# Second layer's edges: query rows issued first in each turn, and the product of queries and keys in five pieces

## The chip, the cores and the metric

The kernel runs on one core of a Trainium2 chip. The metric is device time in microseconds (us) of one execution, and the median of the runs counts. In the profile PE is TensorE, PEld its weight loads, DVE is VectorE, ACT is ScalarE, POOL is GpSimd and SP is SyncE, which here only issues transfers.

## The reference

Four layers work on 6250 nodes of 256 features and 100,000 edges, each added to the nodes after a layer norm: a graph attention layer, a feed-forward layer on chosen nodes, a second graph layer, and a feed-forward layer with four experts routed by a third attention. The change is in the second graph layer. Cut to what it does for the edges:

```
q, k, v = projections of the nodes, 4 heads of 32
e = (edge_attr @ W_edge.T) @ We.T                # per edge, 128 wide
alpha = sum over a head of  q[dst] * (k[src] + e)
expa = exp(alpha - segment_max(alpha, dst)[dst])
out = segment_sum((v[src] + e) * expa / segment_sum(expa, dst)[dst], dst)
```

## The kernel before

The edges are sorted by destination and laid out as 128 lanes of 782 columns, so that a lane holds 782 edges in a row. `attend_edges`, called by `l1_gnn`, walks the columns in T = 46 turns of BC = 17 columns. One turn t needs three inputs:

- Edge attributes, loaded by SP into one of two buffers `ea` (L1541), then turned by PE (L1587), copied by ACT (L1616) and multiplied by a weight on PE (L1599) into PSUM, in five groups of at most four columns. The load for turn t waits until PE has turned the edges of turn t-2 (the counter `ea_used`).
- Keys and values of the source nodes, gathered by POOL into one of three buffers `kv` (L1573): one indirect transfer of 128 rows for a column, 17 in a turn. Of a buffer that was used before, POOL waits for a third at a time (`freed`, raised by DVE at L1745).
- Query rows, loaded by SP into one of two buffers `qd` (L1546). Only the first edge of a segment has its row there, and DVE carries it to the next columns (`carry_query`, L1671). The load for turn t waits for `q_used`.

DVE's program for a turn has two halves. `score(t)` adds the edge embedding to keys and values (L1682, five groups, one operand in PSUM), multiplies queries and keys in one instruction over 17 columns (L1685), reduces over a head (L1686), and takes running maxima (L1692, L1693) and differences (L1698, L1699). `sum_up(t)` starts at L1714 and then, column by column, adds up the weighted values (L1726) with a `carry_query` of turn t+2 between each two; both instructions read two operands in SBUF, and waits stand between them. Before L1714 it waits until the query rows of turn t+2 have landed. ACT takes the exponentials and scales the values (L1645), with the copies L1616 for turn t+2 in between.

The order is written out by hand: DVE runs score(t+1) and then sum_up(t); SP issues, in iteration t, the edges of turn t+4, the query rows of turn t+2, and, when sum_up(t) is done, the store of its sums (L1561). All of SP's transfers stand in one queue, so that what waits there holds what is behind it. `Links` is a counter that DVE raises and waits for itself: `mark` raises it, `settle` waits for all that is marked, `link` does both.

Of the kernel before, what the change touches and what calls it, by code (L numbers as in the profile page):

```python
# [7 lines left out]
ALU = mybir.AluOpType  # L8
# [115 lines left out]
def flat(t, w):  # L124

    return t[:].rearrange("p a b -> p (a b)")
# [1367 lines left out]
def attend_edges(nc, g, s, wedge, keep, reset, qfirst, kvtable, sums, last):  # L1494
# [6 lines left out]
    T = C // BC  # L1501
# [3 lines left out]
    groups = [range(k, min(k + GC, BC)) for k in range(0, BC, GC)]  # L1505
# [3 lines left out]
    qd = [s.sb(f"qd{h}", [P, BC, MSG]) for h in range(2)]  # L1509
# [22 lines left out]
    def cols(t):  # L1532
        return slice(t * BC, (t + 1) * BC)

    with s.block() as block:
        @block.sync
        def _(sp):
            def load_edges(t):
                if t >= 2:
                    sp.wait_ge(ea_used, t - 1)  # L1540
                sp.dma_start(ea[t % 2][:], rows[:, cols(t), :]).then_inc(ea_got[t % 2], 16)  # L1541

            def load_queries(t):
                if t >= 2:
                    sp.wait_ge(q_used, t - 1)
                sp.dma_start(qd[t % 2][:], qrows[:, cols(t), :]).then_inc(q_got[t % 2], 16)  # L1546

            for t in range(2):
                load_edges(t)
            for t in range(2):  # L1550
                load_queries(t)
            for t in range(2, 4):
                load_edges(t)
            for t in range(T):
                if t + 4 < T:
                    load_edges(t + 4)
                if t + 2 < T:
                    load_queries(t + 2)
                sp.wait_ge(done, t + 1)
                sp.wait_ge(peaked, t + 1)  # L1560
                sp.dma_start(out[:, cols(t), :], ob[t % 2][:]).then_inc(stored[t % 2], 16)  # L1561
            for h in range(2):
                sp.wait_ge(stored[h], 16 * (T // 2))
# [100 lines left out]
        @block.vector  # L1664
        def _(v):
            ln = Links(v, dve)

            def carry_query(t, k):
                before = qd[t % 2][:, k - 1, :] if k else qd[1 - t % 2][:, BC - 1, :]
                col = t * BC + k  # L1670
                return v.scalar_tensor_tensor(out=qd[t % 2][:, k, :], in0=before, scalar=keep[:, col:col + 1],  # L1671
                                              in1=qd[t % 2][:, k, :], op0=ALU.mult, op1=ALU.add)

            def score(t):
                h = t % 2
                keys = kv[t % KV][:, :, 0:MSG]
                v.wait_ge(got[t % KV], 16 * BC * (t // KV + 1))
                for gi, cs in enumerate(groups):
                    part = kv[t % KV][:, cs[0]:cs[0] + len(cs), 0:2 * MSG].rearrange("p c (z m) -> p c z m", z=2)
                    e = pe_[gi][:, 0:len(cs) * P].rearrange("p (c o m) -> p c o m", o=1, m=P).to_broadcast([P, len(cs), 2, P])  # L1680
                    v.wait_ge(e_ready, t * NG + gi + 1)
                    v.tensor_tensor(part, part, e, ALU.add).then_inc(e_read, 1)  # L1682
                v.wait_ge(e_read, (t + 1) * NG)
                ln.settle()
                ln.link(v.tensor_tensor(keys, qd[h][:], keys, ALU.mult))  # L1685
                ln.mark(v.tensor_reduce(sc[:, :, 1:].rearrange("p h c -> p c h"),  # L1686
                                        keys.rearrange("p c (h d) -> p c h d", h=HEADS), AX.X, ALU.add))
                ln.link(v.tensor_copy(sc[:, :, 0:1], mb[1 - h][:, :, BC:B1]))
                v.wait_ge(mapped, 2 * (t + 1))
                if t >= 2:  # L1690
                    v.wait_ge(peaked, t - 1)
                ln.link(v.tensor_tensor_scan(flat(mb[h], HB), flat(fresh[h], HB), flat(sc, HB), 0.0, ALU.add, ALU.max))  # L1692
                ln.link(v.tensor_tensor_scan(flat(top, HB)[:, ::-1], flat(until[h], HB)[:, ::-1], flat(mb[h], HB)[:, ::-1], 0.0,  # L1693
                                             ALU.add, ALU.max))
                if t >= 2:
                    v.wait_ge(weighed, t - 1)
                    v.wait_ge(done, t - 1)
                ln.mark(v.tensor_tensor(wd[h][:, :, 1:], sc[:, :, 1:], top[:, :, 1:], ALU.subtract))  # L1698
                v.scalar_tensor_tensor(out=wd[h][:, :, 0:1], in0=mb[h][:, :, 0:1], scalar=reset[:, t * BC:t * BC + 1],  # L1699
                                       in1=top[:, :, 1:2], op0=ALU.add, op1=ALU.subtract).then_inc(scored, 1)  # L1700

            def sum_up(t):
                h = t % 2
                more = t + 2 < T
                if t >= 2:
                    v.wait_ge(stored[h], 16 * (t // 2))
                if more:
                    v.wait_ge(q_got[h], 16 * ((t + 2) // 2 + 1))
                v.wait_ge(weighed, t + 1)
                if t:  # L1710
                    v.wait_ge(done, t)
                ln.settle()
                before = ob[1 - h][:, BC - 1, :]
                ln.mark(v.tensor_tensor(dc[:, 0:MSG].rearrange("p (h d) -> p h d", h=HEADS),  # L1714
                                        before[:, 0:MSG].rearrange("p (h d) -> p h d", h=HEADS),
                                        wd[h][:, :, 0:1].to_broadcast([P, HEADS, OUTC]), ALU.mult))
                ln.mark(v.tensor_tensor(dc[:, MSG:S], before[:, MSG:S], wd[h][:, :, 0:1].rearrange("p h o -> p (h o)"), ALU.mult))
                ln.settle()
                for k in range(BC):
                    v.wait_ge(scaled, t * BC + k + 1)  # L1720
                    to, add = ob[h][:, k, 0:S], kv[t % KV][:, k, MSG:]
                    if k == 0:
                        ins = v.tensor_tensor(to, dc[:], add, ALU.add)
                    else:
                        col = t * BC + k
                        ins = v.scalar_tensor_tensor(out=to, in0=before, scalar=keep[:, col:col + 1], in1=add,  # L1726
                                                     op0=ALU.mult, op1=ALU.add)
                    before = to
                    carried = ln.n
                    if k < BC - 1:  # L1730
                        ln.mark(ins)
                    else:
                        ins.then_inc(done, 1)
                    summed = ln.n
                    if more:
                        ln.settle(carried)
                        if k == 1:
                            v.sem_inc(q_used, 1)
                        ln.mark(carry_query(t + 2, k))
                    if k < BC - 1:  # L1740
                        ln.settle(summed)
                    else:
                        v.wait_ge(done, t + 1)
                    if k + 1 in cut:
                        v.sem_inc(freed, 1)  # L1745

            for h in range(2):
                ln.mark(v.memset(fresh[h][:], -BIG))
                ln.mark(v.memset(until[h][:], -BIG))
            ln.mark(v.memset(mb[1][:], 0.0))  # L1750
            ln.mark(v.memset(ob[1][:, BC - 1, :], 0.0))
            v.wait_ge(q_got[0], 16)
            v.wait_ge(q_got[1], 16)
            ln.settle()
            v.sem_inc(cleared, 1)
            for k in range(1, BC):
                ln.link(carry_query(0, k))
            for k in range(BC):
                ln.link(carry_query(1, k))
            v.sem_inc(q_used, 1)  # L1760
            score(0)
            for t in range(T):
                if t + 1 < T:
                    score(t + 1)
                sum_up(t)
            v.wait_ge(done, T)
            v.wait_ge(peaked, T)
            v.tensor_copy(last[:], ob[(T - 1) % 2][:, BC - 1, :]).then_inc(lastd, 1)
            v.wait_ge(lastd, 1)
# [706 lines left out]
```

## Time and profile before

| | before |
|---|---|
| median of 3 runs | 5634.76 us (5630.25 to 5640.84) |
| profiled execution, own time | 5637.05 us |
| its span, first to last instruction | 5635.0 us |
| busy in the span: PE, DVE, ACT, POOL | 39%, 56%, 30%, 54% |
| stage of the second layer's edges, first to last gather | 2212.9 to 3434.3 us |
| gathers of that stage (L1573), 782 | 875.5 us busy, mean 1120 ns |

No engine is busy most of the whole span, since the stages have different limits. The change touches one stage, a fifth of the time, and is to be read from there. In a row of a timeline, the first number is the start in us from the span's start, the second the time from the first instruction's start to the last one's end, and what stands in brackets is how long the engine was idle before and what ended it. "xN" means N instructions merged into a row.

### The profile page before, as it was taken

How to read it: one execution, taken by the hardware profiler on the slowest of the kernel's cores; microseconds unless marked ns; L12 is line 12 of the kernel's file. 1: busy time of each engine (PE TensorE's matmuls, PEld its weight loads, DVE VectorE, ACT ScalarE, POOL GpSimd, SP SyncE). 2: the span in 40 equal slices, each digit the busy share in tenths (PEclk: the TensorE clock that was granted, in tenths of full speed). 3: DMA queues.
4: the chain of work that ended last, by engine and by line, in shares of the span. 5: the costliest groups of instructions: out<-in, count | busy, mean ns of one | idle time of the engine just before them, and what ended most of it. 6: DMA issues, size and time to landing. Idle time of an engine off the chain costs nothing. (4 is left out here: it accounts for less than half of the span.)

```text
span 5635.0 us, 48325 instructions
## 1 busy us (share of the span) xinstructions
PE 2181.8 (39%) x8512; PEld 1628.3 (29%) x8512; DVE 3144.0 (56%) x9492; ACT 1697.0 (30%) x5507; POOL 3039.4 (54%) x3013
## 2 busy tenths in 40 slices
PE   0400000003319987455445542310456665556400
PEld 0300000002217754333333331110445544445300
DVE  4466777777892246777777777685322222222217
ACT  1133333331003311666666664102122212222100
POOL 3477777775000005777777774203377777777750
PEclk9755555556659998555555555655578887878755
DMA  2478888884008004555555552000312222222215
GB/s 79 98 271 304 300 291 299 302 304 135 23 5 364 0 20 141 179 194 189 193 183 194 187 194 100 21 0 27 69 30 40 43 40 38 40 38 40 35 49 195
DMA packets 248261, 740.58 MB, mean 131 GB/s; under 512 B 85474, under 2 KB 140556, under 8 KB 218412
## 3 DMA queue, kind: packets, MB, share of 16 engines
q1 hardware_dynamic: 111596, 487.98, 23.5%
q0 software_dynamic: 121760, 237.55, 16.0%
q10 hardware_dynamic: 14752, 13.51, 0.8%
q14 instruction: 119, 0.97, 0.1%
q8 instruction: 34, 0.56, 0.0%
HBM read 459.94 MB, written 278.91 MB: 131 GB/s over the span
## 5 line engine op out<-in xcount | busy, mean ns | idle before, releaser
L1971 POOL DMA_INDIRECT x1l_ge<-rtable,x1e_src x1024 | 978.7, 956 | 333.2 <-issue 311.4
L1573 POOL DMA_INDIRECT g1e_kv<-kvtable,g_src x782 | 875.5, 1120 | 353.2 <-issue 225.4
L950 POOL DMA_INDIRECT g0e_zg<-ztable,g_src x782 | 771.7, 987 | 265.8 <-issue 243.4
L1645 ACT ACTIVATE g1e_kv<-g1e_kv 128x32 f32<-128x32 f32 x3128 | 689.7, 314 | 0.0
L1599 PE MATMUL g1e_pe<-g_wedge,g1e_eat 64*128 64x128 f32 x1564 | 415.0, 440 | 604.4 <-DVE g1e_kv L1682 582.6
L1599 PEld LDWEIGHTS g1e_pe<-g_wedge,g1e_eat 64*128 64x128 f32 x1564 | 350.3, 324 | 688.8 <-issue 680.4
L761 PE MATMUL car_pr<-car_diag,g_ones 128*128 128x128 f32 x24 | 9.5, 501 | 1234.5 <-DVE car_diag L716 1234.5
L2106 PE MATMUL x1l_ph<-x1l_xt,x1r_w 128*128 128x320 f32 x1280 | 382.8, 459 | 230.6 <-ACT x1l_ht L2150 230.0
L997 DVE SCALAR_TENSOR_TENSOR g0e_ob<-g0e_ob,g0e_wd,g0e_zg 128x256 f32<-128x256 f32 x782 | 381.4, 488 | 71.0 <-ACT g0e_zg L1020 12.4
L2116 PE MATMUL x1l_py<-x1r_w,x1l_ht 128*128 128x256 f32 x1600 | 368.8, 392 | 25.6 <-DVE x1l_yb L2022 25.6
L618 POOL DMA_INDIRECT qfirst<-g1p_q,qs_ai x50 | 49.1, 982 | 603.9 <-DVE qkv_out L1797 603.9
L761 PEld LDWEIGHTS car_pr<-car_diag,g_ones 128*128 128x128 f32 x24 | 6.0, 310 | 1238.2 <-DVE car_diag L716 1238.2
L2106 PEld LDWEIGHTS x1l_ph<-x1l_xt,x1r_w 128*128 128x128 f32 x1280 | 257.8, 203 | 347.7 <-ACT x1l_ht L2150 240.2
L2022 DVE TENSOR_TENSOR x1l_yb<-x1l_py,x1r_b 128x256 f32<-128x256 f32 x200 | 84.7, 424 | 472.9 <-PE x1l_py L2116 472.8
L2116 PEld LDWEIGHTS x1l_py<-x1r_w,x1l_ht 128*128 128x128 f32 x1600 | 316.4, 198 | 74.6 <-DVE x1l_yb L2022 26.0
L1020 ACT ACTIVATE g0e_zg<-g0e_zg,g0e_wd 128x256 f32<-128x256 f32 x782 | 316.9, 494 | 3.5
L970 DVE CUSTOM_DVE_ANT_0 g0e_ea<-g0e_ea,g0e_wew 128x256 f32<-128x256 f32 x782 | 275.7, 417 | 8.9 <-DMA g0e_ea<-in_edge_attr 7.3
L1671 DVE SCALAR_TENSOR_TENSOR g1e_qd<-g1e_qd,g1e_keep 128x128 f32<-128x128 f32 x781 | 268.6, 344 | 13.0 <-DMA g1e_qd<-qfirst 11.8
L555 POOL DMA_INDIRECT seg_rows<-keys,seg_gi x100 | 94.6, 946 | 327.7 <-DVE seg_gi L531 297.9
L2029 DVE TENSOR_TENSOR x1l_sc<-x1l_ge,x1e_adst 128x128 f32<-128x128 f32 x32 | 12.3, 384 | 461.3 <-DMA x1l_ge<-rtable,x1e_src 461.3
L1726 DVE SCALAR_TENSOR_TENSOR g1e_ob<-g1e_ob,g1e_keep,g1e_kv 128x132 f32<-128x132 f32 x736 | 256.1, 348 | 2.5 <-ACT g1e_kv L1645 0.8
L1616 ACT ACTIVATE g1e_eat<-g1e_pt 64x512 f32<-64x512 f32 (+1 forms) x230 | 119.3, 519 | 433.2 <-PE g1e_pt L1587 433.1
(431 smaller groups left out, 4953.1 us busy)
## 6 DMA issues: line engine op xcount, KB each, us to landing
gat_sums<-g0e_ob SPq DMA_DIRECT2D x46, 2193.0 KB, 8.3
g0e_ea<-in_edge_attr SPq DMA_DIRECT2D x46, 2176.0 KB, 13.9
msg_sums<-g1e_ob SPq DMA_DIRECT2D x46, 1156.0 KB, 4.5
qfirst<-f_zero SPq DMA_DIRECT2D x46, 1088.0 KB, 27.0
g1e_qd<-qfirst SPq DMA_DIRECT2D x46, 1088.0 KB, 7.2
expert_outputs<-x1l_yb SPq DMA_DIRECT2D x40, 640.0 KB, 3.0
x1g_y<-expert_outputs SPq DMA_DIRECT2D x10, 2560.0 KB, 9.6
g1e_ea<-in_edge_attr SPq DMA_DIRECT2D x46, 544.0 KB, 4.0
```

What stands on the lines that cost most here:

```text
L950: pool.indirect_dma_start(zg[h][:, k, :], None, ztable, bass.IndirectOffsetOnAxis(ap=g.src[:, col:col + 1], axis=0)).then_inc(z_got[h], 16)
L970: ins = v.tensor_tensor_reduce(ea[h][:, k, :], ea[h][:, k, :], wew[:], 1.0, 0.0, ALU.mult, ALU.add, ew[:, k:k + 1])
L997: ins = v.scalar_tensor_tensor(out=ob[h][:, k, 0:D], in0=before[:, 0:D], scalar=wd[h][:, 0, k:k + 1], in1=zg[h][:, k, 0:D], op0=ALU.mult, ...
L1020: act.activation(zg[h][:, k, 0:D], zg[h][:, k, 0:D], ACT.Copy, scale=wd[h][:, 1, k:k + 1]).then_inc(scaled[h], 1)
L1573: pool.indirect_dma_start(kv[t % KV][:, k, 0:2 * MSG], None, kvtable, bass.IndirectOffsetOnAxis(ap=g.src[:, col:col + 1], axis=0)).then_in ...
L1599: ins = pe.matmul(pe_[gi][:, z * P:(z + 1) * P], eat[n % 2][:, z * P:(z + 1) * P], wedge[:], start=True, stop=True)
L1645: ins = act.activation(vv, vv, ACT.Copy, scale=kv[t % KV][:, k, 2 * MSG + a:2 * MSG + a + 1])
L1671: return v.scalar_tensor_tensor(out=qd[t % 2][:, k, :], in0=before, scalar=keep[:, col:col + 1], in1=qd[t % 2][:, k, :], op0=ALU.mult, op1 ...
L1726: ins = v.scalar_tensor_tensor(out=to, in0=before, scalar=keep[:, col:col + 1], in1=add, op0=ALU.mult, op1=ALU.add)
L1971: pool.indirect_dma_start(ge[k][:, c, :], None, table, bass.IndirectOffsetOnAxis(ap=src[:, col:col + 1], axis=0)).then_inc(got[k], 16)
L2106: ins = pe.matmul(ph[u % 4][:, 0:hw], w1[:, k, ch * P:(ch + 1) * P], xt[:, k, z * hw:(z + 1) * hw], start=(k == 0), stop=(k == 1))
L2116: ins = pe.matmul(py[n % 2][:, 0:D], ht[q % 2][:, c, j * P:(j + 1) * P], w2[:, q * HC + c, :], start=(c == 0), stop=(c == HC - 1))
```

## The change

Three edits. SP issues the query rows of turn t+3 first in iteration t, ahead of the edges of turn t+4 (before: the rows of turn t+2, behind them); the rows of turn 2 get a place of their own ahead of the loop. DVE raises `q_used` for the first time after score(0), not before it, since that load now stands ahead of the wait that used to cover score(0). And the product of queries and keys is five instructions, over the same groups of 4, 4, 4, 4 and 1 columns as the additions, with no wait between them; the reduction waits for all five.

```diff
-                if t + 2 < T:
-                    load_queries(t + 2)
...
+            load_queries(2)
             for t in range(T):
+                if t + 3 < T:
+                    load_queries(t + 3)
                 if t + 4 < T:
                     load_edges(t + 4)
                 sp.wait_ge(done, t + 1)
...
-                ln.link(v.tensor_tensor(keys, qd[h][:], keys, ALU.mult))
+                for cs in groups:
+                    few = slice(cs[0], cs[0] + len(cs))
+                    ln.mark(v.tensor_tensor(keys[:, few, :], qd[h][:, few, :], keys[:, few, :], ALU.mult))
+                ln.settle()
...
+            score(0)
             v.sem_inc(q_used, 1)
-            score(0)
```

On SP, at the start of the stage, before; `g1e_ea` are the buffers of edge attributes, `g1e_qd` those of query rows, `msg_sums` takes the sums, and the number is that of the buffer:

```order
L1541 DMA g1e_ea0<-in_edge_attr_64 128x1088
L1546 DMA g1e_qd0<-qfirst 128x2176
L1561 DMA msg_sums<-g1e_ob0 128x2312
L1541 DMA g1e_ea1<-in_edge_attr_64 128x1088
L1546 DMA g1e_qd1<-qfirst 128x2176
```

The same queue after the change, from the rows of turn 2 on:

```order
L1546 DMA g1e_qd0<-qfirst 128x2176
L1546 DMA g1e_qd1<-qfirst 128x2176
L1541 DMA g1e_ea0<-in_edge_attr_64 128x1088
L1562 DMA msg_sums<-g1e_ob0 128x2312
L1546 DMA g1e_qd0<-qfirst 128x2176
```

Before, these are the edges of turn 4, the query rows of turn 2, the store of turn 0, the edges of turn 5 and the rows of turn 3; after, the query rows of turns 2 and 3, the edges of turn 4, the store of turn 0 and the query rows of turn 4. The rows have moved ahead of the edges, and ahead of the store they are those of one turn later.

On DVE, in a score, before:

```order
L1682 TENSOR_TENSOR g1e_kv1<-g1e_kv1,g1e_pe3 128x4x256
L1682 TENSOR_TENSOR g1e_kv1<-g1e_kv1,g1e_pe4 128x256
L1685 TENSOR_TENSOR g1e_kv1<-g1e_qd0,g1e_kv1 128x17x128
L1686 TENSOR_REDUCE g1e_sc<-g1e_kv1 128x17x4
L1688 COPY g1e_sc<-g1e_mb1 128x4
```

and after, with the names not told apart by buffer:

```order
L1688 TENSOR_TENSOR g1e_kv<-g1e_qd,g1e_kv 128x4x128 x4
L1688 TENSOR_TENSOR g1e_kv<-g1e_qd,g1e_kv 128x128
L1690 TENSOR_REDUCE g1e_sc<-g1e_kv 128x17x4
L1692 COPY g1e_sc<-g1e_mb 128x4
L1696 SCALAR_TENSOR_TENSOR g1e_mb<-g1e_fresh,g1e_sc 128x72
```

One multiplication over 17 columns has become four over 4 columns and one over 1; what follows it is the same.

## Rows read from the trace of the kernel before

**Rows 1.** Waits from 2240 to 3445 us: engine line <- releaser: us, times, longest.

```profile
DVE g1e_dc L1714 <- DMA g1e_qd<-qfirst: 271.8, 42, 7.7
POOL g1e_kv L1573 <- DVEq L1745: 121.4, 41, 4.4
```

**Rows 2.** Timeline of SP's queue, in the middle of the stage.

```profile
2807.46 0.33 SPq L1541 DMA_DIRECT2D g1e_ea<-in_edge_attr  x1
2807.83 0.43 SPq L1546 DMA_DIRECT2D g1e_qd<-qfirst  x1
...
2824.28 0.33 SPq L1561 DMA_DIRECT2D msg_sums<-g1e_ob  x1
```

**Rows 3.** Timeline of DVE, same stretch: start of a sum_up, then the next score.

```profile
2815.09 0.29 DVE L1714 TENSOR_TENSOR g1e_dc<-g1e_ob,g1e_wd 128x128 f32<-128x128 f32 x1 [6.43 <-DMA g1e_qd<-qfirst]
...
2824.47 4.94 DVE L1682 TENSOR_TENSOR g1e_kv<-g1e_kv,g1e_pe 128x1024 f32<-128x1024 f32 x5
...
2829.45 2.42 DVE L1685 TENSOR_TENSOR g1e_kv<-g1e_qd,g1e_kv 128x2176 f32<-128x2176 f32 x1
...
2841.76 0.31 DVE L1714 TENSOR_TENSOR g1e_dc<-g1e_ob,g1e_wd 128x128 f32<-128x128 f32 x1 [6.23 <-DMA g1e_qd<-qfirst]
```

**Rows 4.** Timeline of PE: the edges loaded at 2807.46 are first turned.

```profile
2836.49 1.06 PE L1587 MATMUL g1e_pt<-g_ident,g1e_ea 128*64 128x128 f32 x4
```

**Rows 5.** Timeline of POOL, same stretch: first and second gather of a turn, ninth, next first.

```profile
2818.76 1.02 POOL L1573 DMA_INDIRECT g1e_kv<-kvtable,g_src  x1 [2.94 <-DVEq L1745]
2820.09 2.61 POOL L1573 DMA_INDIRECT g1e_kv<-kvtable,g_src  x1 [0.30 <-issue]
...
2830.65 2.04 POOL L1573 DMA_INDIRECT g1e_kv<-kvtable,g_src  x1 [0.30 <-issue]
...
2845.45 1.02 POOL L1573 DMA_INDIRECT g1e_kv<-kvtable,g_src  x1 [2.75 <-DVEq L1745]
```

**Rows 6.** All gathers of the stage: the page's group, then the line's durations.

```profile
L1573 POOL DMA_INDIRECT g1e_kv<-kvtable,g_src x782 | 875.5, 1120 | 353.2 <-issue 225.4
...
L1573 POOL DMA_INDIRECT g1e_kv<-kvtable,g_src x782: 942/946/2940, 2212.9 to 3434.3; - x196
```

**Rows 7.** The last turns: SP's queue without an edge load, then DVE's timeline.

```profile
3390.27 0.43 SPq L1546 DMA_DIRECT2D g1e_qd<-qfirst  x1
...
3401.14 0.29 DVE L1714 TENSOR_TENSOR g1e_dc<-g1e_ob,g1e_wd 128x128 f32<-128x128 f32 x1
...
3411.44 4.94 DVE L1682 TENSOR_TENSOR g1e_kv<-g1e_kv,g1e_pe 128x1024 f32<-128x1024 f32 x5 [0.84 <-DMA g1e_kv<-kvtable,g_src]
...
3437.73 4.94 DVE L1682 TENSOR_TENSOR g1e_kv<-g1e_kv,g1e_pe 128x1024 f32<-128x1024 f32 x5 [5.80 <-DMA g1e_kv<-kvtable,g_src]
```

**Rows 8.** POOL's gathers there: during two sum_ups (groups: busy, mean ns), then single ones.

```profile
L1573 POOL DMA_INDIRECT g1e_kv<-kvtable,g_src x6 | 7.5, 1256 | 1.8 <-issue 1.8
...
L1573 POOL DMA_INDIRECT g1e_kv<-kvtable,g_src x6 | 7.5, 1250 | 1.8 <-issue 1.8
...
3408.54 1.02 POOL L1573 DMA_INDIRECT g1e_kv<-kvtable,g_src  x1 [0.30 <-issue]
...
3416.72 2.94 POOL L1573 DMA_INDIRECT g1e_kv<-kvtable,g_src  x1 [0.30 <-issue]
```

**Rows 9.** Last layer: four multiplications with no wait between (L2051), and gathers begun meanwhile.

```profile
4261.52 0.87 DVE L2051 TENSOR_TENSOR x1l_ge<-x1l_ge,x1l_wd 128x128 f32<-128x128 f32 x4
...
4261.97 1.24 POOL L1971 DMA_INDIRECT x1l_ge<-rtable,x1e_src  x1 [0.30 <-issue]
...
5348.72 0.87 DVE L2051 TENSOR_TENSOR x1l_ge<-x1l_ge,x1l_wd 128x128 f32<-128x128 f32 x4
...
5348.99 1.41 POOL L1971 DMA_INDIRECT x1l_ge<-rtable,x1e_src  x1 [0.30 <-issue]
```

**Rows 10.** First layer: products of two operands, each with an accumulator read behind it.

```profile
276.27 0.42 DVE L970 CUSTOM_DVE_ANT_0 g0e_ea<-g0e_ea,g0e_wew 128x256 f32<-128x256 f32 x1
...
276.43 1.08 POOL L950 DMA_INDIRECT g0e_zg<-ztable,g_src  x1 [0.30 <-issue]
```

## The prediction

> **What bounds the kernel now.** I read the waits of the stage first, then the queues that end them, then POOL. DVE's largest wait in the stage is for query rows: 271.8 us in 42 turns, nearly 6.5 a turn [rows 1]. The timeline shows why. SP issues the edges of a turn at 2807.46 and the query rows right behind, at 2807.83 [rows 2]; the edges wait for PE, and PE turns those of the turn needed only in the middle of a score, since its PSUM banks come free with the additions of that score. So the rows land some 7 us later, when DVE has finished the score and idled 6.43 us; in the next turn it is 6.23 us [rows 3]. They could have been asked for a whole half turn earlier.
>
> The second wait to look at is POOL's: 121.4 us in 41 turns for the release of a buffer by sum_up [rows 1]. A turn lasts 2845.45 - 2818.76 = 26.7 us from one such wait to the next [rows 5]. In it POOL works nearly all the time: 17 gathers of 0.946 us (the median [rows 6]) with 0.305 us of issue between (225.4 us over 740 gaps [rows 6]) are 17 x 1.251 = 21.3 us, and some gathers take 2.61 and 2.04 us instead [rows 5]. For the whole stage: from 2212.9 to 3434.3 + 0.9 are 1222.3 us, the floor is 782 x 1.251 = 978 us, so 244 us lie above it. Of these 875.5 - 782 x 0.946 = 136 us are gathers that took longer [rows 6], and 121.4 less the 0.305 of each gap, 109 us, are the wait for buffers.
>
> DVE without its wait would need 11.06 us for a score (2841.76 - 6.23 - 2824.47 [rows 3]) and 9.46 for a sum_up (3411.44 - 0.84 - 3401.14 [rows 7]): 20.5 us. That is under POOL's floor. So whoever removes the wait for query rows meets POOL next, and not 6.4 us a turn but the distance to POOL's own turn is to be had.
>
> **The change part by part.** *Query rows first.* The load of turn t+3 now waits for `q_used` alone, which sum_up(t) raises in its second column, about 1 us after L1714. It is needed at the next L1714, a turn later, and lands in about 7 us: the wait of 6.4 us goes whole. This is seen in the trace itself: for the last turns there are no more edges to load, the rows are issued at once behind the store (3390.27), and the sum_up at 3401.14 starts without waiting [rows 7]. What is late next shows there too: the following score waits 0.84 us, and the one after it 5.80 us, for gathers [rows 7].
>
> *Edges behind them.* In the same queue, the edges of turn t+4 now stand behind a wait for sum_up(t), so they go out some 2 us later than at 2807.46. PE first needs them at 2836.49 [rows 4], 29 us later, and PE's turn gets no more than a few us shorter. Priced at nothing: even if they take the 7 us of the query rows, which are twice their size, more than 15 us of cover are left. The store behind still waits for the end of sum_up, as before. `q_used` after score(0) delays one load by one score, long before it is needed: nothing.
>
> *The gathers during sum_up.* With DVE never idle between score and sum_up, POOL is not held by buffers any more: the first third of a buffer is released six columns into sum_up, 11.06 + 6/17 x 9.46 = 14.4 us after the score's start, and POOL, which is then at the next turn's gathers, asks for it some 22 us after that start. So POOL runs through all of sum_up, where today the wait for buffers takes the place of some gathers. In the last turns it did run through two of them, six gathers each at means of 1256 and 1250 ns [rows 8], so (1256 - 946) x 6 = 1.86 and (1250 - 946) x 6 = 1.82 us above the floor, 1.84 on average. In one turn of now it is 1.66 us in a single gather of 2.61 [rows 5].
>
> *The product in five pieces, on DVE.* Four more instructions. The trace has no such run, so bounds: four multiplications over 512 elements in all take 0.87 us [rows 9], and one over 2176 takes 2.42 [rows 3]; at the rate of the latter the 512 would be 0.57, so an instruction more costs 0 to 0.10 us, the run 0 to 0.4. I take 0.25, the run then lasts 2.67. DVE idles 4 us a turn once POOL bounds, so this is hidden there; if DVE bounded it would be 46 x 0.25 = 12 us.
>
> *The same, on POOL.* What does the run do to a gather that begins in it? Today the single product holds it: one that starts at 2830.65, 1.20 us into the product of 2829.45 to 2831.87, takes 2.04 us and ends 0.82 us after the product [rows 3, 5]. Five pieces could let it in between two of them. The nearest rows are those of the last layer, where four multiplications of two SBUF operands follow one another with no wait between, as the pieces will: a gather begun at 4261.97 ends at 4263.21, 0.82 us after the run's end at 4262.39, and one begun at 5348.99 ends 0.81 us after the run's end [rows 9]. These are the first and the last of eleven gathers begun in such a run or at its start, and all eleven end 0.81 or 0.82 us behind the whole run. None got in between two pieces. The other end: products with an accumulator read behind each hold a gather only to 1.08 us [rows 10]; but there an instruction of another kind stands between. I take the nearer row: the run holds POOL to its end, as one product did.
>
> Which gather meets it follows from the gathers themselves, once POOL bounds: score starts when the turn's last gather has landed, 2.90 us (3411.44 - 3408.54) or 3.43 us (3437.73 - 3434.3) after that gather's start [rows 6 to 8], the product 4.98 us later [rows 3], so 7.88 or 8.41 us after it; gathers follow each 1.251 us, the seventh at 8.76, that is 0.88 or 0.35 us into the run. It ends 0.82 us after the run, so it takes 2.67 - 0.88 + 0.82 = 2.61 or 3.14 us, 1.66 or 2.19 above the floor: 1.93 on average. (The 2.94 us of the gather at 3416.72 [rows 8] is this case with a product in one piece.)
>
> **The sum.** POOL's turn becomes 21.27 + 1.84 + 1.93 = 25.0 us. For the stage: 44 sum_ups x 1.84 + 45 products x 1.93 = 168 us above the floor, where 244 are now; 76 us are saved. The profiled execution took 5637.05 us; 5637.05 - 76 = 5561. It lies 2.3 us over the median of the runs, so I forecast 5559, in round numbers 5560 us. Of 272 us of wait that go, 196 come back as a wait for gathers. With the landing at either end (1.66 to 2.19) and the run between 2.42 and 2.8 us, this case reaches from 5540 to 5580.
>
> **The rivals.** *The pieces let POOL in.* Then a gather waits for the rest of one piece of 0.6 us, about 0.5 us in all a turn: 44 x 1.84 + 45 x 0.5 = 103, saved 141, time 5494. For it speaks [rows 10], against it [rows 9].
>
> *A hold lasts one instruction.* Then the pieces let POOL in, and in sum_up, too, each of seven gathers takes 1.02 instead of 0.946 us: 44 x 0.52 + 45 x 0.5 = 45 us above the floor, saved 199, time 5436. Against it are the gather of 2.61 us in a sum_up whose instructions take a third of a us each [rows 5], and [rows 9]. The Trainium skill (SBUF — State Buffer, section "SBUF: two separate sides") has the pair of ports that DVE and GpSimd share as a lock that one instruction holds from start to end, for DVE also where it has two SBUF inputs; by that rule cutting an instruction should help, and the time would be this one. The trace agrees that a gather waits for such an instruction, and disagrees that it gets in behind each.
>
> *Slower: sum_up starves POOL.* If of the six gathers in a sum_up two take 2.61 us, as the second of a turn does now [rows 5], and the others 1.02, this is 2 x 1.66 + 4 x 0.07 = 3.6 in place of 1.84, and POOL's turn 26.8 us, the present one; that is the point from which it decides. With three it is 28.4 us and 44 x 1.6 = 70 us slower than the present turn of 26.8: 5705. The two whole sum_ups of the trace had no gather of this size, 1.84 in sum.
>
> *One long gather more.* One of 2.61 us in place of one of 1.02, beyond what I count: 44 x 1.6 = 70 of the 76 us are gone: 5629, within 0.2% of now. Here belongs, too, that the change doesn't do what it says, rows that land late for another reason: turns as now, with 0.25 us for the pieces, 5646. There is no reason for it: 25 us of room for a landing of 7.
>
> **How the numbers follow.** Forecast 68%; pieces let POOL in 15%; a hold of one instruction 5%; one long gather more 6%, half of it faster by a little; starved in sum_up 6%. A difference under 0.2%, 11 us, is about what a measurement of this kernel can't tell from none. Faster: 68 + 15 + 5 + 2 = 90%; same 4%; slower 6%. The range of 8 in 10 leaves out the single-instruction case with half of the pieces' case below, and the slow cases above: 5485 to 5600.
>
> **What would show it.** The waits of the changed trace: no wait of L1714's successor for query rows, and the additions waiting for gathers some 4 us a turn, 170 to 200 us in all. POOL's waits for buffers gone, its gathers at one after the other, with a mean near 1160 ns. In every turn one gather of 2.6 to 3.2 us that ends 0.8 us behind the five pieces; were none above 1.6 there, the pieces let POOL in and the time is near 5494. Six gathers in sum_up, 1.8 us above the floor. Query rows issued about 1 us into sum_up. Wrong would be a DVE that waits for edges or PE, or a POOL that still waits for buffers.

## The result, and the profile after

| | before | after |
|---|---|---|
| median of 4 runs | 5634.25 us | 5476.32 us (5474.47 to 5477.73) |
| profiled execution: own time, span | 5637.05, 5635.0 us | 5477.73, 5475.8 us |
| gathers of the stage, busy | 875.5 us, mean 1120 ns | 825.2 us, mean 1055 ns |

The ratio is 0.9718, with a 95% interval of 0.9702 to 0.9735: 158 us less, where 75 were forecast, and 9 us below the low end of the range. The direction was right; the size was not.

The waits of the stage after the change, as in [rows 1] (engine line <- releaser: us, times, longest):

```profile
DVE g1e_kv L1683 <- DMA g1e_kv<-kvtable,g_src: 115.4, 39, 8.8
...
POOL g1e_kv L1574 <- DVEq L1749: 1.5, 5, 0.3
```

No wait for query rows is left in sum_up; it was 271.8 us. POOL's wait for buffers went from 121.4 to 1.5 us, and DVE now waits for gathers, 115.4 us. SP's queue, to be set beside [rows 2]:

```profile
2808.82 0.33 SPq L1546 DMA_DIRECT2D g1e_qd<-qfirst  x1
2809.19 0.43 SPq L1541 DMA_DIRECT2D g1e_ea<-in_edge_attr  x1
2817.06 0.33 SPq L1562 DMA_DIRECT2D msg_sums<-g1e_ob  x1
```

DVE, as in [rows 3]; the sum_up at 2807.78 starts at once, and the next additions wait 0.49 us for gathers:

```profile
2801.43 2.74 DVE L1688 TENSOR_TENSOR g1e_kv<-g1e_qd,g1e_kv 128x512 f32<-128x512 f32 x5
...
2807.78 0.29 DVE L1718 TENSOR_TENSOR g1e_dc<-g1e_ob,g1e_wd 128x128 f32<-128x128 f32 x1
...
2817.78 4.95 DVE L1683 TENSOR_TENSOR g1e_kv<-g1e_kv,g1e_pe 128x1024 f32<-128x1024 f32 x5 [0.49 <-DMA g1e_kv<-kvtable,g_src]
```

POOL in the same turn, as in [rows 5]: the gather that begins in the run of five, and three in sum_up.

```profile
2801.78 1.16 POOL L1574 DMA_INDIRECT g1e_kv<-kvtable,g_src  x1 [0.30 <-issue]
...
2810.92 1.28 POOL L1574 DMA_INDIRECT g1e_kv<-kvtable,g_src  x1 [0.30 <-issue]
2812.51 1.02 POOL L1574 DMA_INDIRECT g1e_kv<-kvtable,g_src  x1 [0.30 <-issue]
2813.83 1.55 POOL L1574 DMA_INDIRECT g1e_kv<-kvtable,g_src  x1 [0.30 <-issue]
```

Here is the difference to the forecast. The run of five lasts from 2801.43 to 2804.17, and the gather ends at 2802.94, 1.23 us ahead of its end. The first piece alone stands in a narrow timeline as

```profile
2801.43 0.69 DVE L1688 TENSOR_TENSOR g1e_kv<-g1e_qd,g1e_kv 128x512 f32<-128x512 f32 x1
```

It ends at 2802.12, and the gather 0.82 us later: the same 0.82 us as behind the single product of before, but behind one piece.

And all gathers of the stage, as in [rows 6]:

```profile
L1574 POOL DMA_INDIRECT g1e_kv<-kvtable,g_src x782 | 825.2, 1055 | 244.3 <-issue 236.4
```

Less the floor of 782 x 0.946 = 739.8 us, 85.4 us of lengthened gathers are left, where the forecast had 168. The 83 us between are the whole miss (5560 - 5476 = 84). Summed over the trace, gathers that begin in the five pieces lose 12.0 of them (forecast: 87), those that begin in the column steps of sum_up 71.2 (forecast: 81). DVE's wait for gathers shows the same 83 us: the forecast had 196, and 115.4 are left.

### The profile page after: what moved, and what is told of

The parts are those of the page before. It is cut to its first block and busy times, and to the rows that moved or that the text cites. A ratio compares the mean times of both kernels' runs of the same rounds, so it can differ in the third digit from the quotient of the medians.

```text
span 5475.8 us, 48509 instructions
## 1 busy us (share of the span) xinstructions
PE 2173.9 (40%) x8512; PEld 1621.7 (30%) x8512; DVE 3160.6 (58%) x9676; ACT 1697.9 (31%) x5507; POOL 2987.9 (55%) x3013
## 5 line engine op out<-in xcount | busy, mean ns | idle before, releaser
L1574 POOL DMA_INDIRECT g1e_kv<-kvtable,g_src x782 | 825.2, 1055 | 244.3 <-issue 236.4
L1683 DVE TENSOR_TENSOR g1e_kv<-g1e_kv,g1e_pe 128x1024 f32<-128x1024 f32 (+1 forms) x230 | 227.5, 1056 | 115.7 <-DMA g1e_kv<-kvtable,g_src 115.4
```

The lines of the kernel that those rows point to most:

```text
L1574: pool.indirect_dma_start(kv[t % KV][:, k, 0:2 * MSG], None, kvtable, bass.IndirectOffsetOnAxis(ap=g.src[:, col:col + 1], axis=0)).then_in ...
```

## The experiments

Three comparisons of four kernels, each comparison on one chip and each on another one; all kernels beside the kernel before, which took 5631 to 5638 us in all of them.

**One product, rows first.** The order of SP's issues without the pieces:

```diff
-                for cs in groups:
-                    few = slice(cs[0], cs[0] + len(cs))
-                    ln.mark(v.tensor_tensor(keys[:, few, :], qd[h][:, few, :], keys[:, few, :], ALU.mult))
-                ln.settle()
+                ln.link(v.tensor_tensor(keys, qd[h][:], keys, ALU.mult))
```

> The changed kernel with the product of queries and keys in one piece again; the query rows stay first. Theory A (the five pieces let POOL's gathers in between them, and this is what the forecast missed): one product holds a gather to its own end, 1.7 to 2.2 us a turn, so POOL's turn is near 25 us and the time 5545 to 5580 us, as the forecast had it for the change itself. Theory B (the pieces do little, and the forecast had the gathers during sum_up too dear): 5476 to 5500 us, like the change.

Measured: 5572.65 us, ratio 0.9887 (0.9871 to 0.9904). That is theory A, and within 13 us of the time that the forecast gave to the whole change. A timeline of DVE, then of POOL, shows the hold to the product's end at 2702.33, with the gather ending 0.82 us later:

```profile
2699.91 2.42 DVE L1686 TENSOR_TENSOR g1e_kv<-g1e_qd,g1e_kv 128x2176 f32<-128x2176 f32 x1
...
2700.05 3.10 POOL L1574 DMA_INDIRECT g1e_kv<-kvtable,g_src  x1 [0.30 <-issue]
```

Gathers begun in the product lose 80.6 us in all, against 12.0 in the change. Those in sum_up lose 109 here, against 71.2, so not all of the 96 us between the two times is the product's.

**Pieces alone.** The kernel before, with the five pieces and nothing else:

```diff
-                ln.link(v.tensor_tensor(keys, qd[h][:], keys, ALU.mult))
+                for cs in groups:
+                    few = slice(cs[0], cs[0] + len(cs))
+                    ln.mark(v.tensor_tensor(keys[:, few, :], qd[h][:, few, :], keys[:, few, :], ALU.mult))
+                ln.settle()
```

> The kernel before with the product in five pieces and the old order of SP's issues. Theory A: the wait for query rows still sets the turn, and the product lies on DVE's path, 0.32 us longer (2.74 for 2.42): 5634 + 46 x 0.32 = about 5649 us. POOL's gathers get shorter by about 1 us a turn, and its wait for buffers longer by as much. Rival: POOL's shorter gathers bring the query rows or the buffers earlier, and the time falls below 5625 us.

Measured: 5619.34 us, ratio 0.9971 (0.996 to 0.9982), a gain of 16 us where I expected a loss of 14. The waits and the group of gathers:

```profile
DVE g1e_dc L1717 <- DMA g1e_qd<-qfirst: 246.5, 42, 7.5
POOL g1e_kv L1573 <- DVEq L1748: 149.9, 42, 5.3
...
L1573 POOL DMA_INDIRECT g1e_kv<-kvtable,g_src x782 | 831.4, 1063 | 381.5 <-issue 225.3
```

The expectation had a wrong path. As I read the waits, the product is not on it: the turn runs from the additions over PE to the release of the edge buffer (SP's edge loads still wait for PE, 430.4 us in 43 turns, 432.0 before), on to the query rows and to sum_up, and DVE's longer product lies in the wait for these rows (271.8 us before). POOL's gathers became 44 us shorter (875.5 to 831.4) and its wait for buffers 28 us longer, which took back most of that. The rows landed in 6.9 us in the median, not 7.2: 42 x 0.3 = 13 us, most of the 16 that were gained. That this is the cause, and why they land sooner, was not tried. Rows first alone gained 62 us and pieces alone 16, both together 158: most of what the pieces are worth comes only once POOL bounds the turn.

**Pieces of one and of two columns.** The change with other sizes:

```diff
-                for cs in groups:
-                    few = slice(cs[0], cs[0] + len(cs))
+                for c0 in range(0, BC, 1):        # or 2
+                    few = slice(c0, min(c0 + 1, BC))
```

> The changed kernel with the product in 17 pieces of one column (128 elements) with no wait between. Theory S (short instructions pass the hold on to the next, as the four multiplications over 128 elements of the last layer do, long ones don't): a gather begun in the run waits to the run's end, 3.5 us long, so it takes 3 to 4 us, POOL's turn gets 2.2 to 2.8 us longer than in the change, and the time is 5570 to 5600 us. Theory P (each contiguous product ends its own hold, and the last layer's are different for another reason, such as their strided operands): no gather in the run over 1.15 us, time 5465 to 5490 us, like the change; DVE's 0.8 us more are covered by its wait for gathers.

> The changed kernel with the product in eight pieces of two columns (256 elements) and one of one, with no wait between. Theory S: if 256 elements are still short, gathers wait to the run's end, 3 us long, and the time is 5550 to 5590 us; if they are long enough, 5465 to 5490 us. Theory P: 5465 to 5490 us in any case, with gathers in the run at most 1.3 us.

Measured: 5534.08 us (0.9817, 0.9801 to 0.9834) with one column, between the two theories; 5484.14 us (0.9735, 0.9719 to 0.9752) with two, as both allowed. With one column the timelines, DVE and then POOL, show both kinds in one run, which ends at 2712.56:

```profile
2708.97 3.59 DVE L1688 TENSOR_TENSOR g1e_kv<-g1e_qd,g1e_kv 128x128 f32<-128x128 f32 x17
...
2709.17 0.95 POOL L1574 DMA_INDIRECT g1e_kv<-kvtable,g_src  x1 [0.30 <-issue]
2710.42 0.95 POOL L1574 DMA_INDIRECT g1e_kv<-kvtable,g_src  x1 [0.30 <-issue]
2711.68 1.71 POOL L1574 DMA_INDIRECT g1e_kv<-kvtable,g_src  x1 [0.30 <-issue]
```

The first two get in at once, the third ends at 2713.39, 0.83 us behind the whole run. So a short instruction can hand POOL's wait on to the next, and doesn't always: the first gather that begins in a run of 17 never took more than 1.10 us (45 runs), and of the 57 later ones 37 were held to the run's end. With two columns, a gather that meets the last pieces ends 0.28 us behind the run's end at 2616.71 and not 0.82:

```profile
2613.74 2.97 DVE L1688 TENSOR_TENSOR g1e_kv<-g1e_qd,g1e_kv 128x256 f32<-128x256 f32 x9
...
2614.67 0.98 POOL L1574 DMA_INDIRECT g1e_kv<-kvtable,g_src  x1 [0.30 <-issue]
2615.96 1.03 POOL L1574 DMA_INDIRECT g1e_kv<-kvtable,g_src  x1 [0.30 <-issue]
```

In all, gathers lose 51.2 us in runs of 128-element pieces, 8.2 with 256 elements, 12.0 with 512 and 80.6 with one of 2176; no gather in runs of 256 or 512 elements was held past the piece it met.

**Two pieces,** of 9 and 8 columns, and **the change again,** in one comparison.

```diff
-                for cs in groups:
-                    few = slice(cs[0], cs[0] + len(cs))
+                for few in (slice(0, 9), slice(9, BC)):
```

> The changed kernel with the product in two pieces, of 9 and 8 columns (1152 and 1024 elements). If a gather gets in behind each piece that is long enough, it waits up to 1.2 us for the end of one, about 0.9 us a turn in place of 0.27 (12.0 us in 45 turns): 5476 + 45 x 0.6 = about 5504 us, and every gather held there ends 0.82 us after a piece. If two pieces are enough for the next gather to miss the product wholly, 5480 us; if they hold like one, 5560 us.

> The changed kernel again, on the chip of the next three, as what they are compared with: 5470 to 5485 us.

Measured: two pieces 5519.93 us (0.9793, 0.9778 to 0.9807), and the change 5540.67 us (0.9826, 0.9812 to 0.9839), 64 us more than when it was first timed. Both expectations missed. Two pieces lose 24.0 us in the product, less than the 45 x 0.9 = 40 that I worked out, and 94 in sum_up. The change loses 10.9 in the product, as at first, but 140 in sum_up instead of 71. So two pieces, dearer in the product by 13 us, were the faster kernel here, by 21 us, through sum_up. Two gathers of the change in one sum_up, and its group:

```profile
2787.70 2.08 POOL L1574 DMA_INDIRECT g1e_kv<-kvtable,g_src  x1 [0.30 <-issue]
2790.08 2.87 POOL L1574 DMA_INDIRECT g1e_kv<-kvtable,g_src  x1 [0.30 <-issue]
...
L1574 POOL DMA_INDIRECT g1e_kv<-kvtable,g_src x782 | 892.9, 1142 | 244.3 <-issue 236.7
```

**A gap in sum_up.** A memset of one element a lane, which reads nothing, behind the `carry_query` of each column, or of each third:

```diff
+    tiny = s.sb("tiny", [P, BC])
...
                         ln.mark(carry_query(t + 2, k))
+                        if k % 3 == 0:            # or always
+                            v.memset(tiny[:, k:k + 1], 0.0)
```

> The changed kernel with a memset of one element a lane behind each carry_query in sum_up, 17 a turn; a memset reads nothing from SBUF. Theory G (the short instructions of sum_up hand the hold on, and one that doesn't read between them lets POOL in): no gather in sum_up over 1.6 us, the 71 us that gathers lose there fall to 20 to 35; but DVE's turn grows by 17 x 0.06 to 0.1 from 20.8 to 22 us or more, above POOL's floor, so the time is 5440 to 5470 us. Rival (the hold does not depend on what stands between): gathers of 2.1 and 2.6 us stay, and the time is that of the change or more, 5475 to 5500 us.

> The same memset behind every third column only, 6 a turn, so DVE's turn grows by 0.4 to 0.6 us and stays under POOL's. Theory G: a gather is let in at the latest 3 columns, 1.6 us, after it asks; those of 2.6 us go, those of 1.3 and 1.55 us mostly stay; 5455 to 5475 us. Rival: 5475 to 5485 us, as the change.

Measured: 5418.37 us (0.961, 0.9597 to 0.9623) and 5415.4 us (0.9605, 0.9591 to 0.9618), faster than theory G had it: a sum_up of the first lasts 9.60 us, one of the second 9.50 and one of the change 9.43, so the memsets cost DVE 0.17 us a turn and not the 1 us and more that I had put in. Gathers, memsets and DVE's wait of the second, from its page, a grouping by line from 2300 to 3300 us, and the waits:

```profile
L1575 POOL DMA_INDIRECT g1e_kv<-kvtable,g_src x782 | 768.2, 982 | 244.3 <-issue 237.9
...
L1746 DVE MEMSET g1e_tiny<- 128x1 f32 x252 | 14.9, 59 | 0.0
...
DVE g1e_kv L1684 <- DMA g1e_kv<-kvtable,g_src: 54.2, 45, 8.8
```

Only 28.4 us above the floor are left (768.2 - 739.8), 23 of them in sum_up; none of the gathers begun there took over 1.07 us, not even between two memsets, where I had expected 1.3 and 1.55 to stay. Whether it is that a memset reads nothing, or that it shifts the rhythm of the columns, was not tried.

**The same on another chip,** the change a third time, one product again, one product with the gap, and the gap again.

> The changed kernel once more. It took 5476.3 us where it was first timed and 5540.7 us in the next comparison; in both traces the gathers in the product lose 11 to 12 us in all, and those in sum_up 71 and 140 us. Theory V (how often a gather is held on through sum_up depends on how POOL and DVE happen to stand to each other on the chip, and is the same in every run there): here 5470 to 5560 us, the runs within 10 us of each other, and the time over 5405 us equal to what sum_up costs the gathers. Rival (the second was a disturbed comparison): 5470 to 5480 us.

> Query rows first, product in one piece, beside the change on the same chip. Theory A: the gather that meets the product loses 1.6 to 1.8 us there (80.6 us in 45 turns in its first trace against 12 in five pieces), so it is slower than the change by 45 x 1.5 = about 70 us if sum_up costs both the same, and by 30 to 120 us if not. Rival: within 15 us of the change.

> Query rows first, product in one piece, and a memset of one element a lane behind every third column of sum_up. With sum_up quiet (23 us in all gathers), what the product costs stands alone: one gather a turn held to the product's end, 1.6 to 2.0 us over the floor, against 0.12 in five pieces: 5415 + 45 x 1.5 to 1.9 = 5483 to 5500 us. If the memsets quiet the product as well, 5415 to 5425 us.

> The change with a memset behind every third column again, on another comparison: if quiet sum_ups don't depend on the chip, 5413 to 5420 us again.

Measured: change 5482.77 us (0.9736, 0.972 to 0.9753), one product 5568.26 (0.9885, 0.9868 to 0.9901), one product with the gap 5472.06 (0.9722, 0.9705 to 0.9738), change with the gap 5415.75 (0.9616, 0.96 to 0.9632). The groups of gathers, in this order:

```profile
L1574 POOL DMA_INDIRECT g1e_kv<-kvtable,g_src x782 | 835.8, 1069 | 244.4 <-issue 236.5
L1574 POOL DMA_INDIRECT g1e_kv<-kvtable,g_src x782 | 915.9, 1171 | 244.5 <-issue 238.0
L1575 POOL DMA_INDIRECT g1e_kv<-kvtable,g_src x782 | 821.1, 1050 | 244.2 <-issue 231.2
L1575 POOL DMA_INDIRECT g1e_kv<-kvtable,g_src x782 | 768.6, 983 | 244.4 <-issue 238.0
```

So the pieces are worth 85.5 us with sum_up as it is, and 56 us with a quiet one. One product with the gap is 11 us below the range that I expected; the product there costs 63 us and not 68 or more, and sum_up 19 and not 23.

The change's own time differs from one comparison to the next, 5476, 5541 and 5483 us, and the traces put the difference into sum_up. Theory V allowed the third time, but it lies only 3 us above the rival's range, and the runs lay 14.5 us apart and not 10, so this run does not decide between them. No comparison was repeated on the same chip, so whether the chip sets it was not shown. With the gap the two times agree, 5415.4 and 5415.75.

All of it is one account: the profiled time, less what the gathers took over 739.8 us, is the same within 10 us for every kernel whose turn POOL bounds.

| kernel | gathers busy | over the floor | in the product / in sum_up | profiled time | time less that |
|---|---|---|---|---|---|
| change | 825.2 | 85 | 12 / 71 | 5477.7 | 5392 |
| change again | 892.9 | 153 | 11 / 140 | 5540.7 | 5388 |
| change third | 835.8 | 96 | 12 / 82 | 5485.1 | 5389 |
| one product | 928.9 | 189 | 81 / 109 | 5579.3 | 5390 |
| one product again | 915.9 | 176 | 89 / 86 | 5570.5 | 5394 |
| one column | 890.2 | 150 | 51 / 98 | 5547.0 | 5397 |
| two columns | 829.9 | 90 | 8 / 80 | 5477.6 | 5388 |
| two pieces | 859.3 | 120 | 24 / 94 | 5512.4 | 5393 |
| gap, each column | 772.3 | 33 | 5 / 28 | 5425.1 | 5393 |
| gap, each third | 768.2 | 28 | 5 / 23 | 5415.1 | 5387 |
| gap, each third again | 768.6 | 29 | 5 / 23 | 5416.7 | 5388 |
| gap, one product | 821.1 | 81 | 63 / 19 | 5470.4 | 5389 |

(Product and sum_up are sums over the gathers that begin there; a few lose some time elsewhere.) The kernel before and pieces alone fit as well once POOL's wait for buffers, less the 0.305 us of each gap, is taken off too: 5637.05 - 136 - 109 = 5392 and 5619.34 - 92 - 137 = 5390.

## Why the prediction was wrong, point by point

- *The wait for query rows goes whole.* Right: 271.8 us to none, with the rows issued 1.04 us into sum_up.
- *POOL bounds next.* Right, and the last turns of [rows 7] had shown it. Its wait for buffers went (1.5 us left), DVE waits for gathers, and the table shows that the time follows POOL's gathers us for us.
- *Edges behind the rows cost nothing.* Right: PE's waits name no edge load in the stage.
- *Sum_up costs the gathers 1.84 us a turn.* Near it in the first trace, 71.2 / 44 = 1.62; in the later comparisons it was 1.9 and 3.2. That it differs from one comparison to the next, with the same kernel, was not in the range's working, so it was luck that this term fitted in the trace that counts.
- *On DVE the run lasts 2.67 us and is hidden.* Right: 2.74 us, under the wait for gathers.
- *"The run holds POOL to its end, as one product did": 1.93 us a turn.* Wrong, and this is the step that failed: 12.0 us in 45 turns, 0.27 each, 75 of the 83 us that were missed. The gather did meet the run where the sum had it, at 2801.78, 0.35 us in; but it was served behind the first piece and took 1.16 us, not 3.14. The four multiplications of [rows 9] were taken as the nearer row because nothing stood between them. They have 128 elements each, the pieces 512; the run of 17 pieces of 128 holds POOL to its end at times, those of 256 and 512 never did. So the missing wait was not what the row should have been chosen by, and size matters. Size alone does not explain [rows 9]: there the gathers that were held were the first ones in their runs, and in the runs of 17 no first one was held on. The operands of [rows 9] are strided, too, and that was not tried.

The case that came true stood among the rivals, at 15% and 5494 us, and its 0.5 us a turn were 0.27. The range cut half of that case off at 5485, which is why the time lies outside. Had the change had no pieces, 5561 of the sum would stand against a measured 5573 and 5568; there sum_up cost 109 and 86 us where the sum has 81, and the product 81 and 89 where it has 87.

The Trainium skill's rule (SBUF — State Buffer, section "SBUF: two separate sides"), a lock that one instruction holds from start to end, describes the pieces of 256 elements and more, where a gather that is held ends 0.82 us behind the end of the piece it met. It is not what short ones do: 2.87 us for a gather among instructions of 0.35 us in sum_up. The 5436 us that it gave were missed by the sum_up that was not quiet; with the gap it is quiet, and the time is 5415.

## What to carry to other kernels

When a wait goes, work out the next engine's whole turn, its floor and what it loses to its neighbours; here the time less what the gathers lost was the same to 10 us in twelve runs, and the forecast missed by one misjudged loss. Where DVE and GpSimd contend, try to cut a long instruction with two SBUF operands into pieces, here of 256 to 512 elements, and look for long rows of short ones: they cost GpSimd as much here (71 to 140 us in the sum_ups of the change) as the one long product did (81 and 89). Six tiny instructions a turn that read nothing, 0.06 us each, were worth another 67 us in the last comparison (5415.75 against 5482.77) and 125 in the one before it; that version beats both kernels.

## What the runs showed of the hardware that I had not expected

Behind an instruction of 128 elements with two SBUF operands a waiting gather can be passed over several times: gathers took up to 2.88 us in sum_up and 2.93 in the runs of 17. Behind a piece of 256, 512 or 1152 elements and behind the whole product of 2176 it was served each time, 0.82 us before its own end. The same kernel took 5476 us when it was first timed and 5541 and 5483 us in the last two comparisons, each time with all runs within 15 us, and the difference was in these passed-over gathers. A memset of 59 ns in every third column ended them in the whole sum_up, also where no memset stood near. Why it reaches so far, and what sets how often gathers are passed over from one time to the next, stays open.
